# The opening of a fused layer: first gate product and one later product group made tile by tile

**Profiler page.** One profiled execution on the slowest core, in us unless ns is written; L12 is line 12 of the kernel. 1 busy time (PEld: TensorE's weight loads), 2 busy tenths in 40 slices (PEclk: granted clock), 3 DMA queues, 4 the chain that ended last, 5 costly groups with the idle time before them and its releaser, 6 DMA issues.

```text
span 509.6 us, 8746 instructions; the slowest of 8 cores (503.7 to 509.6 us)
## 1 busy us (share of the span) xinstructions
PE 489.3 (96%) x2658; PEld 237.5 (47%) x2658; DVE 364.9 (72%) x685; ACT 197.2 (39%) x313; POOL 125.6 (25%) x197
## 2 busy tenths in 40 slices
PE   3799999999999999998999999999999999999996
PEld 1454555555444444444555444444444444444442
DVE  4858888777788889957576767677766678966534
ACT  2534455555434334565511443343333342111111
POOL 2625332422327100346243521211111000000000
PEclk9999999999999999999899999999999999999999
DMA  7999999999999941286689885655666400042342
GB/s 215 229 105 154 158 160 142 163 158 159 141 146 208 152 133 43 87 277 216 199 165 219 172 172 84 95 85 89 86 90 89 68 1 0 22 145 94 100 138 84
DMA packets 37598, 66.79 MB, mean 131 GB/s; under 512 B 3311, under 2 KB 12911, under 8 KB 37552
## 3 DMA queue, kind: packets, MB, share of 16 engines
q0 software_dynamic: 18672, 36.19, 48.2%
q1 hardware_dynamic: 15072, 26.22, 16.0%
q10 hardware_dynamic: 3808, 3.81, 2.6%
HBM read 89.28 MB, written 8.39 MB: 192 GB/s over the span
## 4 chain that ended last, share of the span: by engine, by line
PE 81%; DVE 7%; DMA 4%; issue 3%; POOL 2%; ACT 1%; DVEq 0%; ACTq 0%; POOLq 0%; SPq 0%
PE bank L496 54%; PE bank L552 20%; PE bank L658 2%; DMA out<-xr 1%; PE bank L676 1%; DMA xr<-xtm 1%; DMA xs<-xtm 1%; PE bank L564 1%; ACT xnt_all L1194 1%; POOL xr L1382 1%; DVE S_w L791 1%; DVE bst L898 1%; DVE bst L899 1%; PE bank L478 1%; PE bank L488 1%
## 5 line engine op out<-in xcount | busy, mean ns | idle before, releaser
L496 PE MATMUL bank<-xs,S_w 128*128 128x512 f16 x552 | 139.2, 379 | 0.0
L496 PE MATMUL bank<-xnT,gu 128*128 128x512 f16 x368 | 94.4, 379 | 0.0
L496 PEld LDWEIGHTS bank<-xs,S_w 128*128 128x128 f16 x552 | 52.5, 98 | 59.8
L1294 POOL DMA_DIRECT2D gu<-wgu x48 | 26.3, 548 | 181.6 <-PE bank L496 161.9
L1104 DVE TENSOR_TENSOR bank<-bank,m 128x512 f32<-128x512 f32 x46 | 32.2, 699 | 37.9 <-PE bank L496 37.3
L496 PEld LDWEIGHTS bank<-xnT,gu 128*128 128x128 f16 x368 | 34.8, 98 | 39.9 <-issue 0.9
L766 DVE SCALAR_TENSOR_TENSOR hT<-bank,sg_all 128x512 f16<-128x512 f32 x69 | 46.0, 685 | 4.5 <-PE bank L496 3.8
L1112 DVE TENSOR_TENSOR m<-bank,m 128x512 f32<-128x512 f32 x46 | 31.8, 691 | 22.4 <-PE bank L496 21.9
L496 PE MATMUL bank<-xs,gu 128*128 128x512 f16 x184 | 47.2, 379 | 0.3 <-DVE m L1112 0.3
L496 PE MATMUL bank<-xnT,S_w 128*128 128x512 f16 x184 | 47.2, 379 | 0.0
L552 PE MATMUL bank<-wd,hT 128*128 128x512 f16 x192 | 45.7, 389 | 0.0
(11 more groups left out here) (170 smaller groups left out, 734.4 us busy)
## 6 DMA issues: line engine op xcount, KB each, us to landing
gu<-wgu POOLq DMA_DIRECT2D x96, 256.0 KB, 7.0
xr<-xtm SPq DMA_DIRECT2D x16, 512.0 KB, 5.5
out<-xr SPq DMA_DIRECT2D x31, 256.0 KB, 2.4
wd<-wdt POOLq DMA_DIRECT2D x24, 256.0 KB, 9.8
xs<-xtm SPq DMA_DIRECT2D x8, 512.0 KB, 4.9
xr<-xpfm POOLq DMA_DIRECT2D x8, 512.0 KB, 10.8
hT<-gu SPq DMA_DIRECT2D x5, 512.0 KB, 10.7
wd<-xtm SPq DMA_DIRECT2D x4, 512.0 KB, 15.5
```

The lines of the kernel that those rows point to most:

```text
L496: mm = pe.matmul(out=out[:], lhsT=weight(d), rhs=moving(d), start=(start and d == 0), stop=(d == 3), skip_group_check=True)
L1294: g.dma_start(out=gu[idx % NGU][:, 0:1024], in_=wgu[idx % NHC][:, 0:1024]).then_inc(ld_gate[idx % NGU], 16)
```

**Starting point.**

| | before |
|---|---|
| device time, median of 2 runs | 509.51 us (509.19 to 509.84) |
| profiled execution, its own time | 511.22 us |
| its span, slowest core (all cores 503.7 to 509.6) | 509.6 us |
| TensorE busy | 489.3 us (96%) |
| VectorE busy | 364.9 us (72%) |
| ScalarE busy | 197.2 us (39%) |
| GpSimd busy | 125.6 us (25%) |
| chain that ended last | TensorE 81%, VectorE 7%, DMA 4%, issue 3% |
| granted TensorE clock, all cores | 0.994 to 1.0 |

**Computes.**

```python
xn = layernorm(x)                                  # x: 4 x 4096 x 1024
q, k, v = xn @ Wq, xn @ Wk, xn @ Wv                # 64 wide
gates = sigmoid(xn @ Wg + bg)
S = decay * S + (k_t * g_t) (x) (v_t * g_t)        # scan over the tokens
attn = (q_t @ S) @ Wo + bo
ffn = (silu(xn @ (w_gate/127).T) * (xn @ (w_up/127).T)) @ (w_down/127).T
out = x + attn * silu(ffn)
```

**Modification.** The stage list of the opening is rewritten. The gate product of k = 0 is made tile by tile (`gate_t`) as the tiles 0 to 3 arrive, and both products of k = 2 tile by tile on tiles 4 to 7 (`gate_t`, `up_t`). The first up weight is requested right behind the first gate weight. Fewer warm-up matmuls run, ScalarE copies all of the tiles 4 to 7 (before it was tiles 1 and 6), the transposes of tiles 4 to 7 use the banks 6 and 7, the second T sum and S sum move from `TS_0` to `TS_1`, `TS_1` stands behind the last `h` and ahead of the read-outs of `kvg` 4 and 5, and the first window starts its first product without the first S sum.

```diff
--- before.py
+++ after.py
@@ -89,20 +89,21 @@
 def stage_order():
 
     order = [("x_load", i) for i in range(8)]
-    order += [("decay_0", 0), ("warm", 13), ("gate_load", 0), ("stats", 0), ("norm", 0), ("up_load", 0), ("tr", 0),
-              ("warm", 6), ("stats", 1), ("norm", 1), ("tr", 1), ("warm", 3),
-              ("stats", 2), ("norm", 2), ("wa_load", 0), ("ev", 0), ("tr", 2), ("warm", 8), ("ev", 1),
-              ("stats", 3), ("norm", 3), ("gate_load", 1), ("tr", 3), ("warm", 4),
-              ("ev", 2), ("stats", 4), ("norm", 4), ("up_load", 1), ("ev", 3), ("decay_1", 0), ("gate_load", 2)]
-    order += [("gate", 0), ("plain", 0), ("up", 0), ("stats", 5), ("norm", 5), ("up_load", 2), ("tr", 4),
-              ("stats", 6), ("norm", 6), ("gate_load", 3), ("tr", 5), ("kvg", 0), ("h", 0), ("ev", 4), ("kvg_ev", 0),
-              ("kvg", 1), ("kvg", 2), ("tr", 6), ("stats", 7), ("norm", 7), ("up_load", 3), ("ev", 5),
-              ("kvg_ev", 1), ("gate", 1), ("plain", 1), ("ev", 6), ("kvg_ev", 2), ("kvg", 3), ("tr", 7),
-              ("ev", 7), ("kvg_ev", 3), ("up", 1), ("gate_load", 4), ("up_load", 4), ("px_load", 0)]
-    order += [("gate", 2), ("plain", 2), ("up", 2), ("h", 1), ("TS_0", 1), ("h", 2), ("kvg", 4), ("kvg_ev", 4),
-              ("px_load", 1)]
-    order += [("gate", 3), ("plain", 3), ("up", 3), ("h", 3), ("TS_1", 1), ("kvg", 5), ("kvg_ev", 5),
-              ("wd_load", 0), ("wd_load", 1), ("decay_2", 0)]
+    order += [("gate_load", 0), ("up_load", 0), ("decay_0", 0), ("warm", 13),
+              ("stats", 0), ("norm", 0), ("tr", 0), ("warm", 6), ("stats", 1), ("norm", 1), ("tr", 1), ("warm", 3),
+              ("stats", 2), ("wa_load", 0), ("ev", 0), ("tr", 2), ("ev", 1), ("norm", 2), ("warm", 4),
+              ("stats", 3), ("gate_load", 1), ("norm", 3), ("gate_t", (0, 0)), ("gate_t", (0, 1)), ("tr", 3),
+              ("stats", 4), ("up_load", 1), ("ev", 2), ("norm", 4), ("gate_t", (0, 2)), ("ev", 3), ("gate_t", (0, 3)),
+              ("plain", 0), ("tr", 4), ("up", 0), ("stats", 5), ("gate_load", 2), ("ev", 4), ("norm", 5),
+              ("stats", 6), ("decay_1", 0), ("up_load", 2)]
+    both = lambda t: [("gate_t", (2, t)), ("up_t", (2, t))]
+    order += both(4) + [("h", 0), ("tr", 5), ("gate_load", 3), ("ev", 5), ("norm", 6), ("stats", 7), ("up_load", 3)]
+    order += both(5) + [("kvg", 0), ("kvg_ev", 0), ("kvg", 1), ("kvg_ev", 1), ("tr", 6), ("ev", 6), ("norm", 7)]
+    order += [("gate", 1), ("plain", 1), ("up", 1), ("gate_load", 4), ("up_load", 4), ("px_load", 0)] + both(6)
+    order += [("tr", 7), ("h", 1), ("ev", 7), ("kvg", 2), ("kvg_ev", 2), ("kvg", 3), ("kvg_ev", 3)] + both(7)
+    order += [("plain", 2), ("gate", 3), ("plain", 3), ("up", 3), ("TS_0", 1), ("h", 2), ("h", 3), ("kvg", 4),
+              ("kvg", 5), ("TS_1", 1), ("kvg_ev", 4), ("kvg_ev", 5), ("px_load", 1), ("wd_load", 0), ("wd_load", 1),
+              ("decay_2", 0)]
 
     slots = [[] for _ in range(4 * NPAIR)]
     slots[4] = [("kvg", 6), ("kvg_ev", 6), ("cw", 0)]
@@ -371,7 +372,7 @@
             return sum(not by_moments(j) for j in range(i + 1))
 
         def xnT_by_act(i):
-            return i in (1, 6) or i >= 8
+            return i == 1 or i >= 4
 
         def xnT_done(i):
 
@@ -388,13 +389,13 @@
             return sem_of[stage], i + 1
 
         side_bank, side_free, at = {}, {}, [None, None]
-        for n, unit in enumerate(u for u in order if u[0] in SIDE and not (u[0] == "tr" and u[1] < 8)):
+        for n, unit in enumerate(u for u in order if u[0] in SIDE and not (u[0] == "tr" and u[1] < 4)):
             side_bank[unit] = bank[6 + n % 2]
             if at[n % 2]:
                 side_free[unit] = read_out(*at[n % 2])
             at[n % 2] = unit
-        for i in range(8):
-            side_bank["tr", i] = bank[2 + i if i < 4 else 4 + i % 2]
+        for i in range(4):
+            side_bank["tr", i] = bank[2 + i]
 
         def gu_loads(idx):
             return 16 * (idx // NGU + 1)
@@ -466,14 +467,10 @@
         def _(pe):
             def gate(k):
                 hc, nh = PLAIN[k]
-                if nh == 0:
-                    pe.wait_ge(ld_gate[hc % NGU], gu_loads(hc))
-                if hc == 0:
-                    pe.wait_ge(*xnT_done((1, 6)[nh]))
-                    pe.wait_ge(*xnT_done(nh * 4 + 3))
-                if k >= 3:
-                    pe.wait_ge(act_silu, k - 2)
-                    pe.wait_ge(dve_h, k - 2)
+                pe.wait_ge(ld_gate[hc % NGU], gu_loads(hc))
+                if k == 3:
+                    pe.wait_ge(act_silu, 1)
+                    pe.wait_ge(dve_h, 1)
                 for dc in range(NDC):
                     mm = pe.matmul(out=bank[2 * (k % 3)][:], lhsT=gu[hc % NGU][:, dc * 128:(dc + 1) * 128],
                                    rhs=xnT[:, dc * NH + nh * 512:dc * NH + nh * 512 + 512],
@@ -482,14 +479,35 @@
 
             def up(k):
                 hc, nh = PLAIN[k]
-                if nh == 0:
-                    pe.wait_ge(ld_up[hc % NGU], gu_loads(hc))
+                pe.wait_ge(ld_up[hc % NGU], gu_loads(hc))
                 for dc in range(NDC):
                     mm = pe.matmul(out=bank[2 * (k % 3) + 1][:],
                                    lhsT=gu[hc % NGU][:, 1024 + dc * 128:1024 + (dc + 1) * 128],
                                    rhs=xnT[:, dc * NH + nh * 512:dc * NH + nh * 512 + 512],
                                    start=(dc == 0), stop=(dc == NDC - 1))
                 mm.then_inc(pe_up, 1)
+
+            def tile_product(out, k, t, c0):
+                for dc in range(NDC):
+                    mm = pe.matmul(out=out[:, t % 4 * 128:t % 4 * 128 + 128],
+                                   lhsT=gu[PLAIN[k][0]][:, c0 + dc * 128:c0 + (dc + 1) * 128],
+                                   rhs=xnT[:, dc * NH + t * 128:dc * NH + t * 128 + 128],
+                                   start=(t % 4 == 0 and dc == 0), stop=(dc == NDC - 1),
+                                   skip_group_check=True)
+                return mm
+
+            def gate_t(k, t):
+                if (k, t) == (0, 0):
+                    pe.wait_ge(ld_gate[0], 16)
+                pe.wait_ge(*xnT_done(t))
+                mm = tile_product(bank[2 * (k % 3)], k, t, 0)
+                if t % 4 == 3:
+                    mm.then_inc(pe_gate, 1)
+
+            def up_t(k, t):
+                mm = tile_product(bank[2 * (k % 3) + 1], k, t, 1024)
+                if t % 4 == 3:
+                    mm.then_inc(pe_up, 1)
 
             def product(out, weight, moving, start):
                 for d in range(4):
@@ -508,18 +526,25 @@
                 S = lambda i, m: lambda d: S_w[i - 1][:, m * 512 + d * 128:m * 512 + (d + 1) * 128]
                 T = lambda i: lambda d: T_w[i - 1][:, d * 512:(d + 1) * 512]
                 if q == 0:
-                    pe.wait_ge(dve_S, 4 * w + 1)
+                    if g != 1:
+                        pe.wait_ge(dve_S, 4 * w + 1)
                     if g == NPAIR:
                         pe.wait_ge(act_final, 15)
                     else:
-                        pe.wait_ge(act_silu, 4 * g)
+                        pe.wait_ge(act_silu, 3 if g == 1 else 4 * g)
+                    if g == 1:
+                        for i in (2, 3):
+                            pe.wait_ge(ld_gate[i], 16)
+                            pe.wait_ge(ld_up[i], 16)
                     product(W_A[0], A(0, 1, 1), B(1, 1), True).then_inc(pe_m1, 1)
+                    if g == 1:
+                        pe.wait_ge(dve_S, 1)
                     product(W_D[0], S(1, 0), T(1), True).then_inc(pe_m5, 1)
                     if g == NPAIR:
                         pe.wait_ge(act_final, 16)
                         pe.wait_ge(dve_sg, 16)
                     else:
-                        pe.wait_ge(dve_h, 4 * g)
+                        pe.wait_ge(dve_h, 3 if g == 1 else 4 * g)
                     product(W_A[1], A(1, 1, 1), B(1, 1), True).then_inc(pe_m1, 1)
                     product(W_D[1], S(1, 1), T(1), True).then_inc(pe_m5, 1)
                 elif q == 1:
@@ -633,8 +658,6 @@
                         pe.matmul(out=bank[7][:, 0:384], lhsT=idb, rhs=kbf, start=True, stop=True)
 
                 elif stage == "tr":
-                    if 4 <= i < 8:
-                        pe.wait_ge(*xnT_done(i - 2))
                     pe.wait_ge(act_norm, i + 1)
                     for dc in range(NDC):
                         mm = pe.transpose(out=ps.bitcast(F16)[:, dc * 128:(dc + 1) * 128],
...
@@ -1065,14 +1092,14 @@
                                            op1=OP.mult).then_inc(dve_h, 1)
 
                 elif stage == "TS_0":
-                    v.wait_ge(*xnT_done(6))
+                    v.wait_ge(*xnT_done(2))
                     v.wait_ge(*xnT_done(7))
                     T_sum(0, 0)
                     S1(i)
+
+                elif stage == "TS_1":
                     T_sum(0, 1)
                     S2(i)
-
```

(7 more changed lines are left out.)

**Predicted.** TensorE was taken as nearly full in the opening and on the chain from the column means product to the end: 509.5 - 2.5 (earlier column means product) + 0.8 (fourth weight) = 507.8 us, range 506.0 to 510.4.

**Effect.** Run time went up by 1.0%.

| | before | after |
|---|---|---|
| device time, median | 508.98 us (507.13 to 511.39) | 514.14 us (512.02 to 517.2) |
| ratio to before, 95% interval | | 1.0102 (1.0075 to 1.013) |
| profiled execution, its own time | 511.22 us | 513.43 us |
| spans of its cores, slowest; mean | 509.6; 506.3 us | 511.9; 509.4 us |
| first window product, mean of 8 cores | 42.04 us | 43.98 us |

The kernel is 1.0% slower, 5.2 us. (Before was timed again beside it; the profiled run of before is one at the upper end of its times, so the two profiles are closer than the medians.) The last row is the first small product of the prefix part, after the first two windows; 4.3 us are lost by then, on the mean of the cores. In a few executions on record one die stays at a lower clock and the time is 40 to 95 us longer; the ratios leave these out.

The account below looks back on a forecast made before the run.

Parts of the forecast that it names:

- The first window product was forecast at 38.9 us: End of the opening on TensorE: first window starts near 38.9 us instead of 42.2, by 1.7 and 1.6 us.
- one whole gate product (1.7 us) as moved ahead: Opening on TensorE: one gate product runs ahead of the 22.3 us stretch, in place of warm-up, worth 1.7 us.
- 1.6 us of waits as filled: Opening on TensorE: pieces for tiles 4 to 7 fill waits of the transposes, about 1.6 us of idle time.
- The wait for the seventh kvg product: Start of the windows: kvg read-outs follow 5.2 us of VectorE sums, so TensorE waits some 1.5 us for the bank.
- The fourth weight: First S sum needs it: landed at 39.06 us before, expected near 37 with DMA engines busy, costing 0.8 us.
- The fear that the earlier up weight would push back what is loaded beside it: Opening loads: the earlier up weight makes the fourth weight or x tiles land a little later; part of the 510.5 us case.
- the opening's shift goes through to the end: From the column means product on, TensorE is on the chain, so its 2.5 us gain (44.7, not 47.25) reaches the end.
- strongest way to a slower kernel: Opening: late fourth weight or x tiles, TensorE waits over 4 us for the seventh kvg product; 510.5 us, no separate chance.

**Why the prediction missed.**

The kernel became 5.2 us slower (514.14 against 508.98 us) where 1.7 us faster was forecast. The main cause of the 5.2 us is VectorE's order at the start of the windows, the paired products behind the plain ones. The changed kernel makes the last six sums, 5.2 us, before it reads out the fifth and sixth kvg products; the seventh needs the bank of the fifth, so it holds TensorE for 1.94 us on every core. Behind that wait TensorE's granted clock falls on three cores of the profiled execution (0.66 between 50 and 55 us on the slowest), which costs 1.7 us more there: from the product for the column means to the first product of the prefix part 6.3 us on that core instead of 4.6 on one that kept its clock. With both read-outs moved ahead of these sums, and nothing else, the ratio to the kernel before went from 1.0102 to 1.0025. The rest is the same effect earlier: idle pieces of TensorE in the opening, after which the clock between 25 and 35 us was 0.83 on five of eight cores, which reached their first window 2.0 us later than the three others. With 24 more warm-up matmuls in these pieces alone the ratio was 1.0055; with both edits 0.9993.

Point by point:

- **The first window product was forecast at 38.9 us; it came at 43.98 us on the mean of the cores (44.68 on the slowest), later than before (42.04). This is the step that failed, and it turned the sign.** The forecast counted one whole gate product (1.7 us) as moved ahead and 1.6 us of waits as filled. Neither happened: between 25 and 35 us TensorE was idle for 1.8 us on the mean, where before it was 1.1. The pieces on the first tiles started at 17.7 to 19.3 us, on six cores when the first gate weight landed: 1.6 us before the old gate product on the mean. But standing ahead of the fourth transpose in TensorE's order they held that one, which went from 18.26 to 19.48 us, and the first up product from 21.80 to 22.22. And the pieces on tile 5 waited 1.26 us for ScalarE's copy of that tile, with kvg products that could have run standing behind them. With the read-outs moved and the warm-up added, the first window came at 43.14 us; moving the fourth transpose ahead of the pieces brought it to 42.44, and the first kvg products ahead of the pieces on tile 5 to 41.38. That is still 2.5 us behind the forecast, and why is open: the first up product was even then only 0.6 us ahead of the kernel before (21.24 against 21.80), not 1.7. No run takes back ScalarE's copy of the second tile, which now stands ahead of the third tile's normalisation and goes with a third transpose 0.7 us later (16.54 against 15.80), or the move of ScalarE's copies and of the banks for tiles 4 to 7: even in the last run a kvg product waited 0.69 us for ScalarE's copy of tile 5.
- **The clock had no term at all, for either place.** The rows of before that the sum used were all at clock 1.00, from a core that kept it in the opening; three other cores of that kernel did not (0.50 to 0.63 between 17.5 and 20 us). It has 34 warm-up matmuls in its idle pieces; the change cuts them to 26, and the sum treated that as free. The Trainium skill, page "TensorE: Matmul & The Clock Gate", section "What's actually happening", says that the throttled state is the default and that activity releases it. The traces here agree: four products of 512 columns start 0.86 us apart at the upper level (2.4 GHz) and 1.71 us at the lower (1.2 GHz), and the falls looked at here stand behind idle time, 1.26 us of it ahead of the pieces on tile 5, 1.94 us ahead of the seventh kvg product, 2 to 3 us in the kernel before.
- **The wait for the seventh kvg product was foreseen, and its mechanism right:** some 1.5 us forecast, 1.94 us measured, with the sums taking the 5.2 us that the forecast gave them. Missing was what the clock adds behind it, 1.7 us on three cores.
- **The fourth weight was given 0.8 us of cost; it cost nothing.** The sum that had waited 3.02 us for it, until 39.06, ran at 40.83 us straight behind the sum before it: VectorE itself came there 4.9 us later (that sum ahead of it started at 39.70 instead of 34.83). When the weight landed is not shown. The fear that the earlier up weight would push back what is loaded beside it is also off: with that request alone moved in the kernel before, the first window stayed at 42.03 us and the ratio at 1.0013 (0.999 to 1.0037).
- **That the opening's shift goes through to the end** held roughly: 4.3 us late at the first product of the prefix part on the mean of the cores, 3.0 us at the end of their spans in the profiled runs, 5.2 us in the medians of the slowest core. One bad core of eight sets the time: over twelve executions of the changed kernel the mean core took 509.5 us and the slowest 512.8, and which core was slowest changed. The kernel before has such cores too: its slowest in the profiled execution, 509.6 us, had lost clock behind a wait of 2.02 us near 240 us, far from the change, while the mean of its cores was 506.3.
- **The prediction's strongest way to a slower kernel**, 510.5 us because the fourth weight or the x tiles come late, had the right place, a long wait for the seventh kvg product, but the wrong cause (over 4 us there, because the weight is late), and its size left the clock out.

**What to carry to other kernels.**

When work is cut into pieces to fill waits, check for each piece what it waits for and what stands behind it on the same in-order engine: a piece that waits for a late weight or copy holds transposes and small products that were ready. A read-out that frees a shared bank belongs ahead of a batch of sums that is needed only later. And price an idle piece of TensorE with the clock that may fall behind it (1.7 us for each fall behind the seventh kvg product here). With eight cores one that loses clock can set the time, so filler matmuls are best removed only where real work takes their place.

**What the runs showed of the hardware that was not expected.**

The clock fell behind short idle pieces, and not on every core: all eight cores of the changed kernel waited the same 1.94 us at the seventh kvg product, but only three (1, 2 and 6) lost clock behind it, and two (2 and 7) with 24 more warm-up matmuls in the opening. The work ahead of the wait and the wait itself are the same on all cores, 5.55 us from the first window product on; what decides which core loses clock is open. Near 240 us of the kernel before, two cores waited for a normalised tile ahead of a transpose, core 1 for 2.16 us and core 3 for 2.02 us, and only core 3 lost clock.

Cutting a product into four pieces of 128 columns costs next to nothing on TensorE itself: 16 such matmuls take 0.89 us (starts 18.84 and 19.73 us in the changed kernel), 56 ns each, so a product of 32 takes 1.78 us against 1.73 us for eight of 512 columns (starts 22.17 and 23.90). The Trainium skill, page "TensorE: Matmul & The Clock Gate", section "Wait — 56ns, not 53.3ns?", has about 55.6 ns for this shape at full clock, and the trace agrees.
